# Decoder layer on eight cores: V's remaining keys placed by four DMAs, a one-column GELU before the feed-forward, and new orders on four engines

### Which function is being tuned?

```python
x = _layernorm(x + softmax(x @ x.T, axis=1) @ x)             # stage A, 16 x 256 x 256, float32
Q, K, V = x @ w_q.T, ctx @ w_k.T, ctx @ w_v.T                # ctx: 77 keys, 16 heads of 16
s = where(mask, -1e9, Q @ K.T / 4)
x = _layernorm(x + (softmax(s) @ V) @ w_o.T + b_o)           # stage B, cross attention
r = rms_norm(x)                                              # stage C, feed-forward; all 256 rows are routed
light = gelu(r * light_gamma @ light_w1 + light_b1) @ light_w2 + light_b2   # 128 hidden
heavy = gelu(r * heavy_gamma @ heavy_w1 + heavy_b1) @ heavy_w2 + heavy_b2   # 1024 hidden
x = _layernorm(x + light + heavy)
```

### What does the change do?

The 16 small products of V's last 26 keys in each `project_v`, and `spread_v_rest` on GpSimd, are taken out. After both sequences' V has been copied to SBUF, four DMAs copy the rows of those keys from `v_f` to their places in `v_turn_rest`; `attend` waits for all four. `copy_v` copies 256 columns in place of 288. ScalarE runs a GELU of one column ahead of `copy_inverse(3)` and `gelu(0)`. The lists of calls of TensorE, VectorE, ScalarE and GpSimd are put in a new order.

```diff
@@ sync
             sp.dma_start(w1_f[:, :, :], w1).then_inc(w1_loaded, 16)
             sp.dma_start(w2_f[:, :, :], w2).then_inc(w2_loaded, 16)
+            sp.wait_ge(turn_cleared, 1)
+            sp.wait_ge(v_copied, SEQS)
+            for r in range(PAIRS):
+                sp.dma_start(v_turn_rest[(r + 1) * BLOCK - FRESH:(r + 1) * BLOCK, :, :, r, 1],
+                             v_f[KEYS - FRESH:KEYS, :, :].rearrange("p b (g q) -> p b g q", q=P)[:, :, :, r * BLOCK + DK:(r + 1) * BLOCK]
+                             ).then_inc(v_rest_spread, 16)
@@ gpsimd
-            def spread_v_rest(b):
...
-                g.tensor_tensor(v_turn_rest[:, b, :, :, 1], v_f[:, b, D:D + BLOCK].rearrange("p (g c) -> p g c", c=DK).unsqueeze(2).to_broadcast(
-                                    [P, GROUPS, PAIRS, DK]),
-                                consts_c[:, BLK_AT:BLK_AT + PAIRS].unsqueeze(1).unsqueeze(3).to_broadcast([P, GROUPS, PAIRS, DK]),
-                                ALU.mult).then_inc(v_rest_spread, 1)
...
             a_power(0)
+            set_limit()
             a_power(1)
             spread_k(0)
-            set_limit()
-            add_bo(0)
-            add_bo(1)
             a_power(2)
             a_power(3)
-            add_bo(2)
+            spread_k(1)
             spread_v(0)
             shift(0)
-            spread_k(1)
             shift(1)
             shift(2)
+            add_bo(0)
+            shift(3)
             low_w1(0, 0)
-            shift(3)
-            spread_v_rest(0)
             shift(4)
...
@@ scalar
-                s_.activation(v_f[:, b], psum[:, KV_BANK, 0:D + BLOCK], ACT.Copy).then_inc(v_copied, 1)
+                s_.activation(v_f[:, b], psum[:, KV_BANK, 0:D], ACT.Copy).then_inc(v_copied, 1)
...
+            def load_gelu_table():
+                s_.activation(table_out[:, :], zero, ACT.Gelu)
...
             a_exponentials(0)
             copy_x(0)
+            a_exponentials(1)
             a_scale(0)
-            a_exponentials(1)
             a_scale(1)
             a_exponentials(2)
             copy_x(1)
+            a_exponentials(3)
             a_scale(2)
-            a_exponentials(3)
             a_scale(3)
...
             high_w1(0, 0)
+            copy_v(1)
+            high_w1(1, 0)
             copy_x1t(1)
             exponentials(0)
-            high_w2(0)
-            copy_v(1)
             exponentials(1)
             copy_q(2)
-            high_w1(1, 0)
             copy_p(0)
             exponentials(2)
...
             high_light(0, 0)
+            high_light(0, 1)
+            load_gelu_table()
+            copy_inverse(3)
             gelu(0)
             high_hidden(0)
-            high_light(0, 1)
             gelu(1)
-            copy_inverse(3)
             high_hidden(1)
...
@@ vector
             a_row_max(0)
+            a_row_max(1)
             a_inverse(0)
-            a_row_max(1)
             a_inverse(1)
             a_row_max(2)
+            a_row_max(3)
             a_inverse(2)
-            a_row_max(3)
             a_residual(0)
+            a_statistics(0)
             a_inverse(3)
-            a_statistics(0)
             a_moment(0)
...
             mask_scores(2)
-            sum_rows(0)
             row_maxima(2)
             mask_scores(3)
+            sum_rows(0)
+            row_maxima(3)
...
+            n_floor(0)
             n_moment(1)
-            n_floor(0)
+            b_moment(0)
             n_floor(1)
-            sum_rows(7)
+            sum_rows(6)
             rms_norm(0)
             rms_norm(1)
-            b_moment(0)
             normalise(2)
+            sum_rows(7)
...
@@ tensor
-                for r in range(PAIRS):
-                    for d in range(DT):
-                        e = t_.matmul(psum[r * BLOCK:(r + 1) * BLOCK, KV_BANK, D:D + BLOCK], ctxT[:, d, b, REST_AT:KEYS],
-                                      wT[:, 2, d].rearrange("p (g q) -> p g q", q=P)[:, :, r * BLOCK + DK:(r + 1) * BLOCK],
-                                      start=(d == 0), stop=(d == DT - 1))
...
-                    pe.wait_ge(v_rest_spread, b + 1)
+                    pe.wait_ge(v_rest_spread, 16 * PAIRS)
...
             score(1)
+            project_v(1)
+            score(2)
             turn_x1(2)
             turn_x1(3)
-            score(2)
-            project_v(1)
             score(3)
...
             up(2)
             up(3)
+            project_out(2)
+            down(0)
             up(4)
-            down(0)
-            project_out(2)
+            down(1)
             up(5)
             project_out(3)
-            down(1)
+            down(2)
```

More of the change, by code:

```diff
@@ L68 @@
 HM_AT = SMALL
-RM_AT, BLK_AT = HM_AT + 2, HM_AT + 4
-CONSTS = HM_AT + 8
+RM_AT = HM_AT + 2
+CONSTS = HM_AT + 4
 def unit(u):
@@ L127, in decoder_layer @@
         kbd = sb("kbd", [P, SEQS, GROUPS, 2, KEYS])
-        v_f = sb("v_f", [P, SEQS, D + BLOCK])
+        v_f = sb("v_f", [P, SEQS, D])
         v_turn = sb("v_turn", [P, SEQS, GROUPS * PAIRS, 2, DK])
@@ L330, in _ @@
             a_power(0)
+            set_limit()
             a_power(1)
             spread_k(0)
-            set_limit()
-            add_bo(0)
-            add_bo(1)
             a_power(2)
             a_power(3)
-            add_bo(2)
+            spread_k(1)
             spread_v(0)
             shift(0)
-            spread_k(1)
             shift(1)
             shift(2)
+            add_bo(0)
+            shift(3)
             low_w1(0, 0)
-            shift(3)
-            spread_v_rest(0)
             shift(4)
             low_w1(1, 0)
+            add_bo(1)
             shift(5)
[L350 to L353, removed]
             spread_v(1)
             low_w1(0, 1)
+            shift(6)
+            shift(7)
             low_w1(1, 1)
@@ L360, in _ @@
             low_w1(0, 2)
+            add_bo(2)
             add_bo(3)
+            low_w2(0)
             low_w1(1, 2)
+            b_power(1)
             low_w2(1)
             low_w2(2)
+            n_power(2)
             low_w2(3)
             low_w2(4)
-            b_power(1)
-            n_power(2)
+            b_power(2)
             n_power(3)
             low_w2(5)
-            b_power(2)
+            low_w2(6)
+            b_power(3)
             join_b2()
-            low_w2(6)
+            low_w2(7)
             add_b2(0)
-            low_w2(7)
             low_w2(8)
             add_b2(1)
+            c_power(0)
             add_b2(2)
-            b_power(3)
+            c_power(1)
             add_b2(3)
-            c_power(0)
-            c_power(1)
             c_power(2)
@@ L500, in _ @@
             high_w1(0, 0)
+            copy_v(1)
+            high_w1(1, 0)
             copy_x1t(1)
             exponentials(0)
-            high_w2(0)
-            copy_v(1)
             exponentials(1)
             copy_q(2)
-            high_w1(1, 0)
             copy_p(0)
             exponentials(2)
+            high_w1(0, 1)
+            copy_p(1)
+            exponentials(3)
             widen(0)
             copy_q(3)
-            copy_p(1)
-            exponentials(3)
-            high_w1(0, 1)
             copy_p(2)
-            high_w1(1, 1)
             exponentials(4)
             copy_inverse(0)
+            widen(1)
             copy_p(3)
-            widen(1)
+            high_w2(0)
+            copy_inverse(1)
             exponentials(5)
-            high_w1(0, 2)
-            copy_inverse(1)
             copy_p(4)
@@ L526, in _ @@
             copy_p(5)
+            high_w1(1, 1)
             widen(2)
@@ L529, in _ @@
             copy_p(6)
+            high_w1(0, 2)
             copy_inverse(2)
@@ L536, in _ @@
             high_light(0, 0)
+            high_light(0, 1)
+            load_gelu_table()
+            copy_inverse(3)
             gelu(0)
             high_hidden(0)
-            high_light(0, 1)
             gelu(1)
-            copy_inverse(3)
             high_hidden(1)
+            high_w2(1)
             gelu(2)
@@ L545, in _ @@
             gelu(3)
+            high_w2(2)
+            high_hidden(3)
             gelu(4)
-            high_hidden(3)
-            high_w2(1)
+            high_hidden(4)
             gelu(5)
-            high_hidden(4)
+            high_hidden(5)
             gelu(6)
-            high_w2(2)
-            high_hidden(5)
             high_hidden(6)
@@ L556, in _ @@
             high_heavy(1, 0)
+            high_hidden(7)
             high_heavy(1, 1)
+            high_light(1, 0)
             gelu(8)
-            high_hidden(7)
+            gelu(9)
+            gelu(10)
             high_hidden(8)
-            gelu(9)
-            high_light(1, 0)
             high_hidden(9)
-            gelu(10)
+            gelu(11)
+            high_hidden(10)
             high_light(1, 1)
-            high_hidden(10)
-            gelu(11)
+            gelu(12)
             high_hidden(11)
-            gelu(12)
             gelu(13)
             high_hidden(12)
+            gelu(14)
```

(117 more changed lines are left out.)

### Where does the old version spend its time?

One profiled execution on the slowest core, in us unless ns is written; L12 is line 12 of the kernel. 1 busy time (PEld: TensorE's weight loads), 2 busy tenths in 40 slices (PEclk: granted clock), 3 DMA queues, 4 the chain that ended last, 5 costly groups with the idle time before them and its releaser, 6 DMA issues.

```text
span 75.7 us, 1524 instructions; the slowest of 8 cores (74.0 to 75.7 us)
## 1 busy us (share of the span) xinstructions
PE 68.2 (90%) x514; PEld 54.2 (72%) x514; DVE 50.5 (67%) x126; ACT 47.0 (62%) x111; POOL 41.9 (55%) x65
## 2 busy tenths in 40 slices
PE   5998999987989999897999999999999999999600
PEld 2346879854566775465765699899999999999500
DVE  0002357796999999999998717499595478814770
ACT  6100987234279899999598999937778625734000
POOL 5000000799487996959996991199999405000050
PEclk9999999999999999999999999999999999999996
DMA  0889999998000000000000000000000000400004
GB/s 8 156 205 162 254 376 321 326 292 346 14 0 0 0 0 0 0 17 0 4 0 0 0 0 0 0 9 0 0 0 0 0 9 0 139 0 0 0 0 139
DMA packets 2455, 5.25 MB, mean 69 GB/s; under 512 B 528, under 2 KB 1296, under 8 KB 2192
## 3 DMA queue, kind: packets, MB, share of 16 engines
q1 hardware_dynamic: 2448, 5.16, 23.6%
HBM read 4.64 MB, written 0.52 MB: 68 GB/s over the span
## 4 chain that ended last, share of the span: by engine, by line
PE 61%; DVE 14%; ACT 8%; DMA 7%; issue 3%; POOL 2%; POOLq 1%; SPq 0%; ACTq 0%
PE psum L1035 17%; PE psum L1044 17%; DMA xT<-x_t 7%; PE psum L933 4%; PE psum L947 4%; DVE probs L624 4%; PE psum L999 4%; DVE row_max L631 3%; ACT attn L395 3%; PE psum L959 3%; PE psum L905 3%; PE psum L976 2%; PE psum L973 2%; ACT x_scaled L406 2%; DVE row_sum L636 2%
## 5 line engine op out<-in xcount | busy, mean ns | idle before, releaser
L476 ACT ACTIVATE psum<-psum,consts_c 128x256 f32<-128x256 f32 x18 | 8.0, 450 | 7.1 <-PE psum L1035 7.0
L298 POOL TENSOR_TENSOR probs<-probs,row_max 128x616 f32<-128x616 f32 x8 | 9.7, 1217 | 3.4 <-DVE row_max L631 3.4
L697 DVE TENSOR_TENSOR hid_l<-psum,hid_h 128x256 fp32r<-128x256 f32 x18 | 7.2, 418 | 5.8 <-ACT hid_h L482 5.8
L1035 PE MATMUL psum<-xn_h,w_h 128*128 128x256 f32 x36 | 10.5, 291 | 0.0
L1044 PE MATMUL psum<-w_h,hid_h 128*128 128x256 f32 x36 | 10.4, 289 | 0.0
L1044 PE MATMUL psum<-w_l,hid_h 128*128 128x256 f32 x36 | 10.2, 282 | 0.0
L1035 PE MATMUL psum<-xn_l,w_h 128*128 128x256 f32 x36 | 10.1, 282 | 0.0
L1035 PE MATMUL psum<-xn_h,w_l 128*128 128x256 f32 x36 | 10.1, 281 | 0.0
L1044 PE MATMUL psum<-w_h,hid_l 128*128 128x256 f32 x36 | 10.1, 280 | 0.0
L287 POOL TENSOR_TENSOR rstd<-mean_var,neg_half 128x1 f32<-128x1 f32 x4 | 2.2, 570 | 11.5 <-DVE mean_var L609 11.5
L327 POOL TENSOR_TENSOR w_l<-w_f,w_h 128x256 fp32r<-128x256 f32 x9 | 6.6, 747 | 3.3 <-ACT w_h L471 3.3
(11 more groups left out here) (95 smaller groups left out, 173.3 us busy)
## 6 DMA issues: line engine op xcount, KB each, us to landing
w_f<-w SPq DMA_DIRECT2D x2, 1152.0 KB, 11.6
wT<-w_att SPq DMA_DIRECT2D x4, 256.0 KB, 6.7
out<-resid SPq DMA_DIRECT2D x4, 128.0 KB, 1.7
rows_b<-rows SPq DMA_DIRECT2D x1, 384.0 KB, 7.2
xT<-x_t SPq DMA_DIRECT2D x2, 128.0 KB, 4.1
xT<-x_t SPq DMA_DIRECT2D x1, 256.0 KB, 5.3
ctxT<-ctx_t SPq DMA_DIRECT2D x1, 256.0 KB, 5.5
mask_sb<-mask SPq DMA_DIRECT2D x1, 38.5 KB, 6.5
```

What stands on the lines that cost most here:

```text
L298: g.tensor_tensor(part, part, row_max[:, u].unsqueeze(2).to_broadcast([P, GH, KEYS]), ALU.subtract).then_inc(shifted, 1)
L476: s_.activation(up_out(n), up_out(n), ACT.Gelu, bias=consts_c[:, c:c + 1]).then_inc(gelu_done, 1)
L697: v.tensor_tensor(hid_l[:, n % RING], up_out(n), hid_h[:, n % RING].bitcast(F32), ALU.subtract).then_inc(hid_low, 1)
L1035: e = t_.matmul(up_out(n), w[:, d, cols], xp[:, b, kind, d], start=(d == 0 and w is w1_h and xp is xn_h), stop=(d == DT - 1 and w is w1_l))
```

### How long did it take before?

| | us |
|---|---|
| median of 3 executions | 77.39 (77.30 to 77.45) |
| the profiled execution, its own time | 77.55 |
| its span, from the first to the last instruction of the slowest core | 75.7 |
| spans of the eight cores | 74.0 to 75.7 |
| busy in the span: TensorE (PE) | 68.2 |
| VectorE (DVE) | 50.5 |
| ScalarE (ACT) | 47.0 |
| GpSimd (POOL) | 41.9 |

### Faster or slower?

Change in run time: -0.84%.

The changed kernel takes 76.80 us (76.50 to 77.02, 6 executions), the kernel before 77.40 us in the same comparison: 0.9916 of it, with a 95% interval of 0.9891 to 0.9942. It is 0.6 us faster. Some executions of several of these kernels are a few per cent slower, with a lower clock on some cores; the medians and ratios here leave them out.

The account below looks back on a forecast made before the run. TensorE bounds the feed-forward, VectorE the middle (TensorE and ScalarE nearly full), so gains must come earlier. Counted gains of 0.9 us, less 0.1 given back, take 77.4 to 76.6 us; range 75.8 to 77.5 us.

Parts of the forecast that it names:

- the early start: Ahead of the middle and feed-forward: gains must come before the feed-forward, and the middle passes on how early it starts.
- stage A: Reordered ScalarE and VectorE work before the first scores of cross attention: counted as a gain of 0.5 us.
- two waits of ScalarE: Each 0.29 us, for a reciprocal between exponential and scale; filling both should end the last scale up to 0.58 us earlier.
- statistics that stood behind the last reciprocal: VectorE's statistics of tile 0, on the chain at 12.34 us behind tile 3's reciprocal, now go ahead of it.
- the first cause: ScalarE's two waits of 0.29 us each for a reciprocal, both to be filled with the next exponential or scale.
- V's first small products: In the first projection of V, on the chain: they delay the first scores and count in full, 0.28 us.
- The second: Small products of V's second projection, 0.28 us: may fall into a wait of TensorE for VectorE, so counted 0.1 us.
- The spreads taken from GpSimd: GpSimd's spreads of V's last keys: off the chain, so no gain counted.
- the four DMAs: Copies of V's last keys, issued at about 22 us, needed near 29 us: counted as nothing.
- exponentials that come late: Cross attention's first exponential now stands behind the copy of the second sequence's x1; 0.1 us given back.
- the rival: V's second projection ahead of x1's turns holds that copy and all exponentials back over 1 us: 77.8 us; slower 0.15.
- the feed-forward: From 43.0 us on, TensorE is busy 28.35 of 28.4 us; a new order there can only add a gap.

### Why was the prediction right, and where its terms were off?

The main cause of the measured outcome, 76.80 us in place of 77.40, is that the first `mask_scores` of cross attention starts 0.67 us earlier after the first row maximum (11.63 in place of 12.30 us). Stage A's new orders give 0.34 us of it; with them alone the kernel took 77.03 us. The small products taken out of V's projection add 0.33 us beside them; with these out alone it took 77.13 us, with both and no other new order 76.63 us. The direction and the early start as its reason were forecast, and the time lay in the range around 76.6 us. That the total came so near is partly luck, since stage A gave 0.16 us less than counted and the small products 0.13 more. Term by term:

- The prediction took the early start to be passed on by the full middle and the full feed-forward. Right: with stage A's orders alone, the two stretches behind kept 23.61 and 30.27 us.
- It counted 0.5 us for stage A, from two waits of ScalarE of 0.29 us each and from statistics that stood behind the last reciprocal. It gave 0.34 us. The step that failed is this term: it followed ScalarE and VectorE, and they stopped being the last. The last scale, forecast up to 0.58 us earlier, ended 0.07 us earlier, since the second wait grew to 0.55 us. With the first wait gone, TensorE runs from its first score products to the first query with no wait that the trace names, and its own work there sets when V's first product starts. On core 7, 0.11 us of the gain come before the first turn of x1; the rest is the wait of 0.22 us between the turns, which is gone. Beside the first cause the second brought nothing (alone it was not tried): with just the exponentials and row maxima moved, the last reciprocal came early by itself, and V's first product started at 8.40 us, with all of stage A's orders at 8.50. The 0.1 us lies in TensorE's own row: the last eight context products and the turns behind them took 1.73 and 0.61 us with the exponentials alone, 1.80 and 0.64 in the changed kernel, where ScalarE waits 0.55 us for the reciprocal that was put behind the statistics; that this wait is the reason isn't shown.
- It counted 0.28 us in full for V's first small products and 0.1 for the second. Beside stage A's orders the first gave 0.33 us (11.96 to 11.63). Alone they gave 0.08, because the first `mask_scores` had a second condition that ended at almost the same time: two tiles to normalise on VectorE, with powers from GpSimd behind `add_bo`. The query moved by 0.30 us, but its place on the chain hid the other branch. The second gave 0.18 us, as the middle's 23.61 became 23.43 us. It wasn't swallowed by VectorE's full row, because it lay ahead of one step that VectorE took late. In the kernel before, the chain of waits runs on TensorE from 21.77 us, through the second small products, to the scores of a later `mask_scores`. That one starts 11.94 us after the first `mask_scores`; with both edits and no other new order it starts after 11.77 us, behind a row maximum and with no wait named. The kernel before, TensorE and VectorE of core 7:

```profile
30.61 0.54 PE L947 MATMUL psum<-kbd,qT 32*128 32x154 f32 x8
31.22 0.80 DVE L624 TENSOR_TENSOR probs<-psum,limit 128x616 f32<-128x616 f32 x1
```

  The spreads taken from GpSimd were counted as nothing. These runs leave them out together with the products, so no run parts the two; in the kernel before, the first of them ended 1.5 us before TensorE's first product with its rows.
- It counted nothing for the four DMAs. Right: TensorE waited for them neither with V copied early nor, in the old order, with the issues from 24.07 us on.
- It gave 0.1 us back in the middle for exponentials that come late. The middle of the changed kernel is 0.11 us longer than with the old orders and the DMAs (23.54 and 23.43). The size was right, the reason not as told. The first exponential stood behind the copy of the second sequence's x1 before too; new is that the copy comes late, behind V's second projection (see the rival below). That this makes the 0.11 us isn't shown, as there is another wait. The new order puts `attend(1)` behind `turn_inverse(1)`, which needs the first normalised block; VectorE then waits for the inverse of the second. No run parts the two. Core 7 of the changed kernel, TensorE, ScalarE, VectorE:

```profile
30.39 0.41 PE L979 MATMUL psum<-ident,inv_wide 128*128 128x128 f32 x2 [0.21 <-DVE attT L646]
```

```profile
32.09 0.39 ACT L443 ACTIVATE invT<-psum 128x256 f32<-128x256 f32 x1 [0.78 <-PE psum L969]
```

```profile
33.02 0.42 DVE L646 TENSOR_TENSOR attT<-psum,invT 128x256 f32<-128x256 f32 x1 [0.57 <-ACT invT L443]
```

- It counted nothing for the feed-forward, and said that a new order there can only add a gap. It did, by 0.13 us. With these orders put back on all four engines the stretch fell from 30.41 to 30.26 us and the kernel took 76.68 us. Half of it is behind the last product: the last tile's normalisation starts 2.16 us after the start of the last product, before it was 2.10 and is so again with the orders put back. In the new list the moment of tile 2 is taken ahead of the residual of tile 3. The other half lies among the products, with no wait named.

The sum was 0.5 + 0.28 + 0.1 - 0.1 = 0.8 us; measured it is 0.34 + 0.33 + 0.18 - 0.11 - 0.13 = 0.6 us.

The rival said that the second projection of V, now ahead of the turns of x1, would hold back the copy of x1 and all exponentials by over 1 us and cost the whole gain. Its delay came, its cost didn't. Counted from the first `mask_scores`, the copy of x1 starts at 3.66 us in place of 2.22, and the first exponential at 4.15 in place of 2.95, 1.2 us later. ScalarE before and after, both on core 7, where the first `mask_scores` started at 19.28 and 17.90 us:

```profile
21.50 0.60 ACT L420 ACTIVATE x1T<-psum 128x512 f32<-128x512 f32 x1 [0.40 <-PE psum L922]
22.23 0.31 ACT L432 ACTIVATE exp_rest<-probs 128x128 f32<-128x128 f32 x1
```

```profile
21.56 0.60 ACT L414 ACTIVATE x1T<-psum 128x512 f32<-128x512 f32 x1 [0.28 <-PE psum L915]
22.05 0.30 ACT L426 ACTIVATE exp_rest<-probs 128x128 f32<-128x128 f32 x1
```

VectorE didn't lack work meanwhile: its new list has the masks and maxima of the next units ahead of the first row sum, and from the first `mask_scores` to 33.02 us it has no wait that the trace names.

The early table load was no gain: it took 1.28 us as before and stood ahead of the first GELU of the feed-forward in both kernels. That GELU starts 2.14 us after the first `up` product (core 1), before it was 1.38 (core 7). The Trainium skill, page "ScalarE: Activation LUTs", section "What ACT_TABLE_LOAD costs", has about 1283 ns for the load and about 1380 ns more for a drain. The trace agrees on the first (1.28 us) and not on the second: the load starts at 42.47 us, as the copy before it ends (41.59 + 0.87), and the GELU follows at 43.77, so the switch costs 1.30 us here.

```profile
41.59 0.87 ACT L455 ACTIVATE xn_h<-psum,consts_c 128x256 fp32r<-128x256 f32 x2
42.47 1.28 ACT L468 ACT_TABLE_LOAD   x1
43.77 0.20 ACT L468 ACTIVATE table_out<-const-float32-0.0 128x1 f32<-128x1 f32 x1
```

### What carries over to other kernels?

Where a later stretch keeps its engine full, look for gains ahead of it and measure each from a common event on the same core; steps of 0.1 us then show that spans and medians hide. Before a wait on the chain is counted in full, look at what else the waiting instruction needs and when that ends: here a second branch ended within 0.02 us of the first, so the small products taken out alone moved the first scores by 0.08 us, and beside stage A's orders by 0.33. The lists of all engines are one order: with the feed-forward's orders put back on three of four engines the kernel took 80.41 us, on all four 76.68, and even on a core whose clock held the feed-forward was 3.1 us longer.

### What did the runs show of the hardware that was not expected?

A GpSimd step that needs a load can decide when the scores start, and differently on each core. With the small products out and the old order, `add_bo` waited 0.46 us for its load on core 0, and with stage A's orders beside it 1.06 us on core 1. In the changed kernel `add_bo` no longer does, but `set_limit`, now between two powers, waits for the mask on core 6, which was the first to reach its row maximum (5.41 us); its first scores came 12.05 us after the first row maximum, where the others have 11.63:

```profile
12.00 0.55 POOL L273 TENSOR_SCALAR limit<-mask_sb 128x308 f32<-128x308 uint8 x1 [0.40 <-DMA mask_sb<-mask]
12.63 0.56 POOL L283 TENSOR_TENSOR rstd<-mean_var,neg_half 128x1 f32<-128x1 f32 x1
```

In the run of 80.41 us, core 7's TensorE was idle 1.33 us ahead of 53.93 us, and its granted clock then fell to 0.50, which is 1.2 of 2.4 GHz; six products then took 1.28 us in place of 0.71. Core 4 had the same. Core 3 had the same wait, of 1.35 us, and kept 1.00; what parts them isn't shown. Windows of core 7 (stretch and length in us, then busy us and instructions of TensorE, its weight loads, VectorE, ScalarE and GpSimd, then the granted clock, the DMA share and GB/s):

```profile
52.00:54.50 2.50, 1.17 (x9) 0.93 (x8) 1.14 (x2) 0.73 (x2) 2.45 (x5) 0.92 0.00 0
54.50:57.50 3.00, 3.00 (x16) 3.00 (x15) 2.25 (x7) 1.22 (x4) 0.40 (x1) 0.50 0.02 5
57.50:60.00 2.50, 2.50 (x23) 2.50 (x22) 0.88 (x3) 1.90 (x6) 2.50 (x5) 1.00 0.00 0
```

The issue of one of the four small DMAs kept SyncE for 0.83 to 1.03 us (3.67 us for all four), and that of one of the large loads of a weight mostly 0.43 us, though the small one moves 6.5 KB and the large one 256 KB.
